# Turning a graph attention layer's probabilities by VectorE blocks and SBUF transfers instead of by TensorE

**Profile.** One profiled execution on the slowest core, in us unless ns is written; L12 is line 12 of the kernel. 1 busy time (PEld: TensorE's weight loads), 2 busy tenths in 40 slices (PEclk: granted clock), 3 DMA queues, 4 the chain that ended last, 5 costly groups with the idle time before them and its releaser, 6 DMA issues. The chain is left out here.

```text
span 205.9 us, 5647 instructions; the slowest of 8 cores (202.5 to 205.9 us)
## 1 busy us (share of the span) xinstructions
PE 190.4 (92%) x1770; PEld 172.7 (84%) x1770; DVE 162.9 (79%) x646; ACT 145.5 (71%) x521; POOL 43.4 (21%) x49
## 2 busy tenths in 40 slices
PE   7999998999999998999999999999989999767872
...
DVE  0267979999974979998899999896998897814663
ACT  2235593746898999968797654899996689995140
...
PEclk9999999999999999999999999999999999997698
DMA  5995430000520000020040020001000001001003
GB/s 131 257 272 200 129 95 12 0 0 3 131 103 0 2 3 2 3 76 3 3 123 9 0 81 0 3 2 53 3 0 0 5 5 51 0 3 53 2 0 105
DMA packets 10030, 9.89 MB, mean 48 GB/s; under 512 B 656, under 2 KB 8976, under 8 KB 10000
## 3 DMA queue, kind: packets, MB, share of 16 engines
...
q10 hardware_dynamic: 144, 0.26, 0.4%
...
## 5 line engine op out<-in xcount | busy, mean ns | idle before, releaser
L745 ACT ACTIVATE te_sb<-te_sb,nmax 128x128 f32<-128x128 f32 x128 | 49.6, 391 | 0.8 <-DVE nmax L1044 0.8
L1044 DVE CUSTOM_DVE_ANT_0 te_sb<-ps,pair_bias_sb 128x128 f32<-128x128 f32 x128 | 28.8, 285 | 5.2 <-PE ps L557 4.9
L692 ACT ACTIVATE e_sb<-leaky_sb,nmax 128x128 f32<-128x128 f32 x48 | 18.7, 393 | 9.5 <-DVE nmax L929 6.7
L745 ACT ACTIVATION_READ_ACCUMULATOR te_sb<-te_sb,nmax 128x1 f32 x128 | 24.4, 190 | 0.0
L678 ACT ACTIVATE xhi<-ps 128x512 fp32r<-128x512 f32 x24 | 14.3, 595 | 9.4 <-PE ps L464 9.3
L568 PE MATMUL ps<-table,te_sb 128*128 128x128 f32 x128 | 17.7, 276 | 2.7 <-ACT te_sb L745 1.9
L861 DVE TENSOR_TENSOR xlo<-ps,xhi 128x512 fp32r<-128x512 f32 x24 | 16.4, 684 | 2.3 <-ACT xhi L678 2.1
L533 PE MATMUL ps<-fp_sb,pt_sb 128*128 128x256 f32 x64 | 16.9, 389 | 1.4 <-ACT pt_sb L702 1.3
L568 PEld LDWEIGHTS ps<-table,te_sb 128*128 128x128 f32 x128 | 14.3, 140 | 4.3 <-ACT te_sb L745 3.8
L725 ACT ACTIVATE ptm_sb<-ps 128x512 f32<-128x512 f32 x32 | 17.1, 597 | 0.7 <-PE ps L568 0.7
L1169 POOL TENSOR_TENSOR rstd_sb<-veps_sb,minus_half 128x2 f32<-128x2 f32 x8 | 7.1, 885 | 44.3 <-DVE veps_sb L1007 44.3
(11 more groups left out here) (129 smaller groups left out, 537.1 us busy)
## 6 DMA issues: line engine op xcount, KB each, us to landing
x<-in_x SPq DMA_DIRECT2D x8, 256.0 KB, 4.2
out<-y SPq DMA_DIRECT2D x8, 256.0 KB, 2.2
xt<-in_x_turned SPq DMA_DIRECT2D x7, 256.0 KB, 6.0
...
xt<-in_x_turned ACTq DMA_DIRECT2D x1, 256.0 KB, 3.5
w<-in_fc_w_t SPq DMA_DIRECT2D x1, 256.0 KB, 5.0
te_sb<-in_Wq_t SPq DMA_DIRECT2D x1, 256.0 KB, 7.4
```

Source lines behind the costliest of these rows:

```text
L692: last = act.activation(at(e[n], pair)[:, g, :], at(lk[n], pair)[:, g, :], ACT.Exp, bias=at(nmax[n], pair)[:, g:g + 1], accum_out=at(rsum[ ...
L745: last = act.activation(at(te2, pair)[:, j, c, g, :], at(te2, pair)[:, j, c, g, :], ACT.Exp, scale=-1.0, bias=at(nmax2, pair)[:, j, c, g:g ...
L1044: last = dve.tensor_tensor_reduce(at(te2, pair)[:, j, c, g, :], bank_of(f"sc{j}", pair)[:, (c * G + g) * P:(c * G + g + 1) * P], at(pair_b ...
```

**Old kernel.**

- time, median of 3 runs: 209.31 us (208.1 to 209.33)
- profiled execution, the span of its slowest core: 205.9 us (cores: 202.5 to 205.9)
- TensorE busy: 190.4 us, 92%
- VectorE busy: 162.9 us, 79%
- ScalarE busy: 145.5 us, 71%
- GpSimd busy: 43.4 us, 21%
- granted TensorE clock of that core, mean: 0.980

**Task.**

```python
x, adj: (128, 128, 256), (128, 128, 128)  float32
x = _L0_gnn_ref(x, adj, ...)      # one head, leaky logits, masked softmax
x = _L1_gnn_ref(x, adj, ...)      # one head, then layer norm

def _L2_gnn_ref(x, adjacency, W_q, b_q, W_k, b_k, W_v, b_v, w_g, b_g):
    ...
    Q = (x @ W_q + b_q).reshape(B, N, H, hd)
    K = (x @ W_k + b_k).reshape(B, N, H, hd)
    V = (x @ W_v + b_v).reshape(B, N, H, hd)
    scores = jnp.einsum('bihd,bjhd->bhij', Q, K) / jnp.sqrt(jnp.float32(hd))
    a = x @ w_g[:D]
    c = x @ w_g[D:]
    soul_bias = a[:, :, None] + c[:, None, :] + b_g
    scores = scores + (soul_bias + jnp.log(adjacency + EPS))[:, None, :, :]
    attn = jax.nn.softmax(scores, axis=-1)
    out = jnp.einsum('bhij,bjhd->bihd', attn, V).reshape(B, N, D)
    return out + x

x = _L3_gnn_ref(x, adj, ...)      # one head, leaky logits, masked softmax
```

**Patch.** For pairs 0 to 5 of layer 2 the probabilities no longer pass through TensorE's transposes and ScalarE's copies. `te2` is laid out by column blocks of 32, VectorE turns each 32x32 block in place (one instruction of 128x512 for each group of heads, `tp2_j`), and SyncE issues 16 transfers per pair that put the 4x4 blocks at their mirrored places in `ptm2` (64 KB each, 2 KB per partition). `pv2` reads `ptm2` with four runs of 32 columns. `ptm2` gets a second buffer. Pairs 6 and 7 stay as they were. All the order lists and the table of banks are new, and the table now goes by place in TensorE's order instead of by pair. The reads and writes of `te2` for the minima and exponentials run in four stretches of 32. The order lists and the bank table are cut in the diff; nothing else is.

```diff
--- before.py
+++ after.py
@@ -38,6 +38,9 @@
 SCALARS = ("L0_gnn_q_b", "L0_gnn_k_b", "L3_gnn_b_q", "L3_gnn_b_k", "L2_gnn_b_g")
 Q_B0, _, B_Q3, _, B_G2 = range(len(SCALARS))
 DIRECT = 2
+BLOCK = 32
+BLOCKS = P // BLOCK
+TURNED2 = tuple(range(0, 6))
 WARM = 10
 
 RINGS = {
@@ -46,7 +49,7 @@
     "fp0": 2, "fp3": 1, "x1": 2, "x2": 3, "x3": 2, "y": 2,
     "qk": 2, "lk": 2, "e": 2, "pt": 2,
     "xt1": 1, "tt1": 1, "xc1": 2, "sum1": 1, "gam1": 1,
-    "qt2": 1, "kt2": 1, "v2": 2, "bias2": 2, "log": 2, "te2": 2, "ptm2": 1, "ot2": 1, "o2": 1,
+    "qt2": 1, "kt2": 1, "v2": 2, "bias2": 2, "log": 2, "te2": 2, "ptm2": 2, "ot2": 1, "o2": 1,
     "small": 2,
 }
 
@@ -61,108 +64,108 @@
 }
 
 BEGINS = {"sc": ("sc0", "sc1", "sc2", "sc3")}
+STEP_OF = {name: step for step, names in BEGINS.items() for name in names}
 
 SYNC_ORDER = """
-adj:2 xt:3 xt:4 xt:5 x:2 adj:3 xt:6 x:3 adj:4 x:4 x:5 xt:7 x:6 adj:5 y:0 y:1 x:7 adj:6 y:2 adj:7 y:3 y:4 y:5 y:6 y:7
+xt:3 adj:2 adj:3 x:2 xt:4 x:3 xt:5 xt:6 sw2:0 x:4 xt:7 adj:4 sw2:1 adj:5 x:5 y:0 sw2:2 y:1 adj:6 sw2:3 x:6 adj:7 x:7
+y:2 sw2:4 y:3 sw2:5 y:4 y:5 y:6 y:7
 """
 
 TENSOR_ORDER = """
...
-pt2_2:1 pt2_0:1 sc:2 pt1:3 kb0:4 pv2:1 pv1:3 ot2:1 pt3:0 pt2_1:2 pv3:0 xt3:1 p0:5 pt2_0:2 p3:1 p0:6 pt0:4 pt2_3:2
...
+s1:2 pt0:3 v2:0 kt2:0 qt2:0 cb2:0 pv0:3 sc:0 pt1:2 xt2:1 xt1:3 pv1:2 v2:1 kt2:1 qt2:1 cb2:1 tt1:3 sc:1 xc1:3 s1:3
+xt2:2 v2:2 pt1:3 pv2:0 pv1:3 ot2:0 qt2:2 cb2:2 kt2:2 xt3:0 sr2:0 sc:2 p3:0 kb3:0 kb0:4 pv2:1 xt2:3 ot2:1 p0:5 pt3:0
...
+cb2:6 xt3:4 xt2:7 sc:6 qt2:7 kt2:7 pt2_1:6 p3:4 v2:7 kb3:4 cb2:7 sc:7 pv2:5 pt2_0:6 pt3:4 pt2_3:6 pt2_2:6 ot2:5 pv3:4
...
 VECTOR_ORDER = """
...
+lo1:3 ac2:1 stats1:2 v2c:1 tp2_0:0 tp2_2:0 mean1:2 bias2:1 gam1:2 tp2_1:0 tp2_3:0 sc3:1 x2:2 row1:3 sc0:1 rinv2:0 z1:3
+lo2:2 max1:3 tp2_3:1 sc2:1 tp2_0:1 ac2:2 sc1:1 rinv1:3 v2c:2 sum1:3 o2:0 stats1:3 x3:0 mean1:3 tp2_2:1 bias2:2 tp2_1:1
...
 BANKS = {
...
-    "pt2_0": (3, 1, 1, 4, 7, 4, 4, 7),
-    "pt2_1": (2, 7, 1, 5, 2, 5, 5, 0),
-    "pt2_2": (5, 4, 6, 1, 0, 6, 0, 2),
-    "pt2_3": (2, 0, 7, 7, 5, 7, 0, 6),
+    "pt2_0": (1, 1),
+    "pt2_1": (6, 7),
+    "pt2_2": (1, 5),
+    "pt2_3": (3, 4),
...
@@ -189,15 +192,24 @@
 
     return [(name, int(pair)) for name, pair in (word.split(":") for word in order.split())]
 
+def places(order):
+
+    taken = {}
+    for step, pair in sorted(steps(order)):
+        taken[step, pair] = sum(name == step for name, _ in taken)
+    return taken
+
 def bank_users():
 
+    place = places(TENSOR_ORDER)
     holder, before = {}, {}
     for step, pair in steps(TENSOR_ORDER):
         for name in BEGINS.get(step, (step,)):
-            for bank in range(BANKS[name][pair], BANKS[name][pair] + PRODUCTS[name]):
+            first = BANKS[name][place[step, pair]]
+            for bank in range(first, first + PRODUCTS[name]):
                 if bank in holder:
                     before[name, pair, bank] = holder[bank]
-                holder[bank] = (name, pair)
+                holder[bank] = (name, place[step, pair])
     return before
 
 def build_program(nc, ins, out):
@@ -218,7 +230,9 @@
             return [ctx.enter_context(nc.semaphore(f"{name}{i}")) for i in range(RINGS[buffer])]
 
         x_loaded, xt_loaded = slot_semaphores("x_loaded", "x0"), slot_semaphores("xt_loaded", "xt0")
+        swapped2 = slot_semaphores("swapped2_", "ptm2")
         adj_loaded, y_stored = slot_semaphores("adj_loaded", "adj0"), slot_semaphores("y_stored", "y")
+        turned2 = (s["turned2_0"], s["turned2_1"], s["turned2_2"], s["turned2_3"])
         exp2_done = (s["exp2_0"], s["exp2_1"], s["exp2_2"], s["exp2_3"])
 
         ps = ctx.enter_context(nc.psum_tensor("ps", [P, 8, 512], F32))
@@ -278,12 +292,19 @@
         spare = [ptm2[:, 0, j, c].rearrange("p g n -> p (g n)") for j in range(QUADS) for c in range(C)]
         spare3 = [y[:, 0, g, :] for g in range(G)] + [y[:, 1, g, :] for g in range(G)]
 
+        place = places(TENSOR_ORDER)
+
+        def place_of(name, pair):
+
+            return place[STEP_OF.get(name, name), pair]
+
         def bank_of(name, pair, part=0):
-            return ps[:, BANKS[name][pair] + part, :]
+            return ps[:, BANKS[name][place_of(name, pair)] + part, :]
 
         def banks_of(name, pair):
 
-            return ps[:, BANKS[name][pair]:BANKS[name][pair] + G, :]
+            first = BANKS[name][place_of(name, pair)]
+            return ps[:, first:first + G, :]
 
         def ready(eng, sem, pair):
 
@@ -305,9 +326,44 @@
 
         def take_bank(eng, name, pair, part=0):
 
-            before = used_before.get((name, pair, BANKS[name][pair] + part))
+            before = used_before.get((name, pair, BANKS[name][place_of(name, pair)] + part))
             if before:
                 eng.wait_ge(drained[before[0]], before[1] + 1)
+
+        def turned_count(pair):
+
+            return sum(p <= pair for p in TURNED2)
+
+        def probs_swapped(eng, pair):
+
+            ring = RINGS["ptm2"]
+            eng.wait_ge(swapped2[pair % ring], 16 * BLOCKS ** 2 * sum(p <= pair and p % ring == pair % ring for p in TURNED2))
+
+        def probs_turned_by_pe(eng, sem, pair):
+
+            eng.wait_ge(sem, place["pt2_0", pair] + 1)
+
+        def te2_read(eng, j, pair):
+
+            before = pair - RINGS["te2"]
+            if before in TURNED2:
+                probs_swapped(eng, before)
+            elif before >= 0:
+                probs_turned_by_pe(eng, made[f"pt2_{j}"], before)
+
+        def te2_block(pair, j, c, g):
+
+            if pair in TURNED2:
+                return at(te2, pair).rearrange("p j c g n -> p (j c g n)")\
+                    .rearrange("p (b k i) -> p k b i", b=BLOCKS, i=BLOCK)[:, (j * C + c) * G + g]
+            return at(te2, pair)[:, j, c, g, :].rearrange("p (b i) -> p b i", i=BLOCK)
+
+        def ptm2_block(pair, j, c, g):
+
+            if pair in TURNED2:
+                return at(ptm2, pair).rearrange("p j c g n -> p (j c g n)")\
+                    .rearrange("p (b k i) -> p k b i", b=BLOCKS, i=BLOCK)[:, (j * C + c) * G + g]
+            return at(ptm2, pair)[:, j, c, g, :]
 
         def graphs(dram, pair):
             return dram[pair * G:(pair + 1) * G].rearrange("g n d -> n g d")
@@ -338,6 +394,17 @@
                 read_out(sp, s["neg1"], pair, "adj0")
                 read_out(sp, s["log_adj"], pair, "adj0")
                 sp.dma_start(at(adj0, pair), graphs(adj_dram, pair)).then_inc(adj_loaded[pair % RINGS["adj0"]], 16)
+
+            def swap_blocks2(pair):
+
+                for turned in turned2:
+                    sp.wait_ge(turned, turned_count(pair))
+                read_out(sp, made["pv2"], pair, "ptm2")
+                source, to = (at(buf, pair).rearrange("p j c g n -> p (j c g n)").rearrange("p (b x) -> p b x", b=BLOCKS) for buf in (te2, ptm2))
+                for a in range(BLOCKS):
+                    for b in range(BLOCKS):
+                        sp.dma_start(to[b * BLOCK:(b + 1) * BLOCK, a], source[a * BLOCK:(a + 1) * BLOCK, b])\
+                          .then_inc(swapped2[pair % RINGS["ptm2"]], 16)
 
             def store_y(pair):
                 ready(sp, drained["pv3"], pair)
@@ -361,7 +428,7 @@
             load_weight(wide["2k"][:, :, 0:D], "L2_gnn_W_k", s["weight2k_loaded"])
             load_weight(wide["2v"][:], "W_v_and_gate", s["weight2v_loaded"])
             load_weight(wide["3"][:, :, 0:D], "L3_gnn_W_fc", s["weight3_loaded"])
-            step = {"xt": load_xt, "x": load_x, "adj": load_adj, "y": store_y}
+            step = {"xt": load_xt, "x": load_x, "adj": load_adj, "sw2": swap_blocks2, "y": store_y}
             for name, pair in steps(SYNC_ORDER):
                 step[name](pair)
             for i, stored in enumerate(y_stored):
@@ -573,15 +640,18 @@
             def weighted_sum2(pair):
 
                 ready(pe, drained["v2"], pair)
-                for j in range(QUADS):
-                    ready(pe, drained[f"pt2_{j}"], pair)
+                if pair in TURNED2:
+                    probs_swapped(pe, pair)
+                else:
+                    for j in range(QUADS):
+                        probs_turned_by_pe(pe, drained[f"pt2_{j}"], pair)
                 take_bank(pe, "pv2", pair)
                 bank = bank_of("pv2", pair)
                 for c in range(C):
                     for g in range(G):
                         for j in range(QUADS):
                             last = pe.matmul(bank[j * HD:(j + 1) * HD, (c * G + g) * P:(c * G + g + 1) * P],
-                                             at(v2, pair)[:, g, (c * QUADS + j) * HD:(c * QUADS + j + 1) * HD], at(ptm2, pair)[:, j, c, g, :],
+                                             at(v2, pair)[:, g, (c * QUADS + j) * HD:(c * QUADS + j + 1) * HD], ptm2_block(pair, j, c, g),
                                              start=True, stop=True)
                 last.then_inc(made["pv2"], 1)
 
@@ -720,7 +790,7 @@
 
             def copy_probs2(j):
                 def emit(pair):
```

(42 more changed lines are left out.)

69 lines of the change are left out of this document (37 added, 32 removed), and 53 rows, old and new, of tables (BANKS, SEMAPHORES).

**After the run.** Change in run time: +24.5%.

The changed kernel took 259.82 us (median of 4 runs, 258.96 to 260.91) against 208.7 us for the kernel before (median of 4, 208.05 to 209.33): a ratio of 1.2447, 95% interval 1.2398 to 1.2497. It is 51 us slower. Where a median in this text mixes runs of a faster and a slower state, the lower runs are given beside it.

What follows compares the result with a forecast made beforehand. The prediction took TensorE to bound the middle until VectorE became the limit there. Some 3 us longer in the middle against 5 to 6 us back elsewhere made a net gain of about 3 us: 206.5 us, range 200 to 213.

Steps and rivals of the forecast that it cites:

- The swap: Layer 2, 16 transfers of 64 KB per pair: one pair's swap should take 5 to 8 us.
- Off the path: Layer 2 transfers: with two buffers and other pairs' work to fill in, the swap was given no time in the sum.
- 177 had been forecast: TensorE's total busy time was to fall from 190.4 to 177 us, with 13.3 us of transposes removed.
- 24 turns: VectorE's added 128x512 f32 block transposes: 0.55 to 0.69 us each, 13 to 17 us, about 15.
- VectorE would become the limit in the middle: From 20 to 170 us, VectorE would need 149 us of 150 and TensorE 133, so the limit changes hands.
- The forecast's 3 us for the middle: The middle stretch would take 153 us, some 3 us longer, with VectorE running at 97% density.
- give back 5 to 6 us in the head and the end: New orders spread VectorE's work into its room at head and end, ScalarE's waits shorten: 5 to 6 us back.
- The strongest way to the other side: VectorE can't be kept dense, the middle stretches by 6 us, the end gives nothing back: 214 us; no chance of its own.

**Why the prediction was wrong.**

- **The main cause.** The kernel got 51 us slower because TensorE stands still once per pair until the swap has landed: the 16 transfers that put VectorE's turned 32x32 blocks at their mirrored places. The swap was put at 5 to 8 us and off the path, so it had no term in the sum. It takes 12.9 us for the first pair, 11.6 to 12.6 for the others, and is on the path. The size came from how long one transfer takes to land; a transfer did land in 2.0 us, but it is the issuing that takes the time: each of the 16 transfers of a pair occupies SyncE for 0.59 us, one after another, 0.63 us apart. "Off the path" failed by itself: TensorE's order reaches the weighted sum 5.0 to 6.0 us after the last turn and, since it is fixed, stands still: 40.1 us in six waits. Even a swap of some 8 us, the upper end of the forecast, which four transfers per pair gave, still left 13.9 us of waits there. With the transfers left out and the turns kept the kernel took 213.57 us instead of 259.82, so some 46 of the 51 us are the transfers. With the same bytes in 4 transfers per pair it took 227.1 us, in 32 it took 316.9 us, which is 0.59 us for every further issue.

The Trainium skill, "DMA: Bandwidth & Descriptors", section "Issuing engines are not separate DMA queues", says that starting transfers from several engines saves only the time it takes to initiate them, usually small beside the transfer. That it saves the time of initiating the traces agree with: with 8 of the 16 issued by GpSimd a queue was done with its half in 4.0 to 6.4 us instead of 10.0 to 11.4 with the whole, and the kernel took 249.2 us. For these transfers of 64 KB that time is not small: 0.59 us of issue beside 2.0 us to land, and 16 times over in series, while the landings overlap.

- **What the prediction left out.** A TensorE that stands still also loses its clock. The granted clock is 1.00 from 20 to 60 us and 0.77 to 0.96 in the stretches with swaps; right after a wait of 7.2 us, 32 matmuls of the weighted sum took 1.93 us, and 1.11 us for the last pair, whose input came in time. So TensorE was busy for 191.6 us with 13.3 us less to do, where 177 had been forecast. With the transfers left out its eight cores were busy for 177.0 to 182.6 us, so some 10 us of it are the swaps'. The Trainium skill, "TensorE: Matmul & The Clock Gate", section "HAM oscillation — how this bites in real kernels", describes waits for transfers that send the clock from 2.4 back to 1.2 GHz each time round the loop; the granted clock of 0.77 from 80 to 105 us, a stretch with two of the six waits' restarts, agrees.

- **VectorE's turns: size and effect.** 24 turns were put at about 15 us, with a range of 13 to 17; they took 16.2 us, 691 ns each. That VectorE would become the limit in the middle was right, but only visible once the transfers were gone: it was then busy for 108.7 of 110 us from 60 to 170 us. Leaving the turns out as well brought 213.6 down to 208.9 us, 4.7 us (3.1 by the lower runs). The forecast's 3 us for the middle can't be compared with this: it was the turns set off against the work taken from TensorE, and no run separates that.

- **The head and the end.** The forecast had the new orders give back 5 to 6 us in the head and the end of the run. The head got later instead. TensorE's 20 warm-up matmuls stand behind the first projections in the new order. On two to four of the eight cores of each profiled kernel with this order the first projections then took 410 to 547 ns each, against 337 to 344 on every core before, and the metric takes the slowest core. In the changed kernel the three such cores took 256.6 to 257.5 us and the other five 250.7 to 251.9, so by this comparison about 5 us of its time are this late start. The late start explains most of why the kernel with transfers and turns both left out, TensorE freed of 13.3 us and ScalarE of 12.8, took 208.9 us, the time of the kernel before: its slowest core, with 547 ns, needed 208.5 us, the five with 340 ns needed 199.5 to 202.7, where the cores of the kernel before needed 202.5 to 205.9. With only the warm-up put back ahead that kernel took 205.4 us, a ratio to before of 0.977 instead of 1.000. Even then its first softmax came 2.8 us later than in the kernel before. What the kernel before would give without its transposes, in its own order, wasn't tried, so where the rest of the 13.3 us went stays open; nor was the warm-up moved in the kernel with its transfers.

- **The range.** The strongest way to the other side was a VectorE that can't be kept dense, 214 us (its terms, 6 us on 209.3, give 215), and the range ended at 213. The kernel without transfers took 213.6 us, but that this is near 214 is luck: VectorE was dense, 99% busy from 60 to 170 us, and what made the kernel late was in part the start, which had no term: its cores with 340 ns needed 203.4 to 208.2 us, those with 422 or 547 ns 208.6 to 209.3. The time of the swap was never worked out from a chain of 16 issues. The table of transfers before gives no duration of an issue, but SyncE's queue in the timeline of before does. Its first eight loads, issued one behind the other, take 0.39 to 0.59 us each and start 0.45 to 0.6 us apart (start, us); these are three of them:

```profile
2.15 0.47 SPq L333 DMA_DIRECT2D xt<-in_x_turned  x1
2.65 0.43 SPq L328 DMA_DIRECT2D x<-in_x  x1
...
4.16 0.59 SPq L340 DMA_DIRECT2D adj<-in_adj  x1
```

Sixteen of those are 7 to 10 us, and 9 to 12 with the 2.2 us that a store took to land.
